# A shared stage that normalises its rows in place on ScalarE, takes its roots from GpSimd and splits its weights on VectorE

## The chip, the core and the metric

The kernel runs on one core of one Trainium2 chip. The metric is the device time of one execution in microseconds. Engines are named as in the profile: PE is TensorE's matmul, PEld its weight load, DVE is VectorE, ACT is ScalarE, POOL is GpSimd, SP is SyncE.

## The reference

The input `x` has 4 x 1024 tokens of 256 channels. Cut to what is computed:

```python
xn = layernorm(x)                                   # no weights, eps 1e-5
xt = layernorm(xn, ln_w, ln_b); x_prev = shift xt by one token
K, V = (xt*m + x_prev*(1-m)) @ W.T                  # m, W of their own
R = sigmoid(the same with mr, Wr)
S = scan(state*decay + K) over the tokens
s = xn + (R * ((S*first + K) * V)) @ Wo.T
logits = xn @ router.T                              # 8 experts, top 2 in 1 of 2 groups
routed = sum of the 2 chosen experts, each silu(x@g)*(x@u) @ d, weighted
shared = (silu(xn @ sw_gate) * (xn @ sw_up)) @ sw_down
out = x + s * silu(routed + shared)
```

## The kernel before

The 4096 tokens are 32 tiles of 128 rows, in 8 groups of 4 tiles (512 tokens). Products that need precision are split in a high and a low part (`hi` is the value cast to fp32r, `lo` the rest) and made of three matmuls. There are four stages: the shared stage (norms, shared expert, router logits), the routing with the start of the time mix, the time mix, and the experts with the gated sum. Only the shared stage is changed, and what the later stages wait for from it.

**Loads.** SP's queue issues `x` in four parts of 8 tiles, with the shared expert's weights behind the first, then `wk_wo` (to `attn_stage`), the experts' weights in two parts and `wr_wv`.

**Norms.** VectorE takes `bn_stats` of each tile (`statistics`), works out mean and variance for a range of tiles in small linked operations, each of which waits for the one before (`first_norm`), has ScalarE take a square root (`root`), and makes a reciprocal and one Newton step (`inverse_root`). It does so for tiles 0 to 7 and then for tiles 8 to 31. `second_norm` gives the scale of the second layernorm for all tiles. VectorE then writes normalised rows to a ring of 8 tiles, `x_norm` (`set_xn`, L790), two groups ahead, and ScalarE copies them back to `rows` (`keep_rows`, L459).

**One group g in steady state.** TensorE: transposes of group g+1 (L1045), the 12 matmuls of gate and up (`gate_up`), the four of the logits (L1078, L1079), the 12 of `down` of group g-1, and four small transposes of the logits (`turn_logits`, L1089). ScalarE: `t_hi` (L454, the high part of the transposed input), `keep_rows`, SiLU (L463), `expert_hi` (L466, high part of one expert's weights), `h_hi` (L470), `shared_store` (L487, the output of `down`). VectorE: `t_lo` (L796), half of `set_xn`, `set_h` (L804), `keep_logits` (L817, copies the logits out of PSUM for `turn_logits`), the other half of `set_xn`, `h_lo` (L810), `read_logits` (L823, L825). GpSimd: the low part of one expert's weights (L342). Groups 2 to 5 are a hardware loop of two groups, the others are written out, and group 0 and 1 have an order of their own in which `gate_up(1)` comes ahead of the transposes of group 2.

The stage ends for VectorE with the sigmoid of the logits (ScalarE, L510), after which it picks the experts (L655 on), and for ScalarE with `set_z` (L516).

Of the kernel before, what the change touches and what calls it, by code (L numbers as in the profile page):

```python
# [64 lines left out]

def run_steps(step, after=None):

    for s in range(SORTED_TILES + DEPTH):
        step(s)
        if after:  # L70
            after(s)


def gated_time_mix_kernel(nc, x, vectors, bias, router, wk_wo, wr_wv, expert_w, out):
# [6 lines left out]
    with ExitStack() as ctx:  # L81
# [44 lines left out]
        weight2 = sb("weight2", [P, TILES])  # L126
        my_place = sb("my_place", [P, SORTED_TILES])
# [58 lines left out]
        x_norm = xring[:, :, 0:C]  # L186
# [22 lines left out]
        var_eps, root_set, norm_set = sem("var_eps"), sem("root_set"), sem("norm_set")  # L209
        rstd2_set = sem("rstd2_set")  # L210
# [105 lines left out]
        def _(pool):  # L316
# [13 lines left out]
            for e in range(EXPERTS):  # L330
# [4 lines left out]
            pool.wait_ge(shared_hi_set, 1)  # L335
            nc.gpsimd.tensor_tensor(wx_lo[:, SHARED], stage[:, SHARED], f32(wx_hi[:, SHARED]),
                                    ALU.subtract).then_inc(shared_w_set, 1)
            pool.wait_ge(attn_hi_set, 1)
            nc.gpsimd.tensor_tensor(wa_lo[:], attn_stage, f32(wa_hi[:]), ALU.subtract).then_inc(attn_lo_set, 1)
            with pool.Fori(0, EXPERTS) as e:  # L340
                pool.wait_ge(experts_hi_set, e + 1)
                nc.gpsimd.tensor_tensor(wx_lo[:, ds(e, 1)], stage[:, ds(e, 1)],  # L342
                                        f32(wx_hi[:, ds(e, 1)]), ALU.subtract).then_inc(experts_lo_set, 1)
# [46 lines left out]
            pool.wait_ge(rows_kept, GROUPS)  # L390
# [43 lines left out]
        def _(act):  # L434
            act.dma_start(vec[:], vectors).then_inc(vec_in, 16)
            act.dma_start(bias_sb[:], bias).then_inc(vec_in, 16)
# [3 lines left out]
            act.wait_ge(vec_in, 32)  # L440
# [3 lines left out]
            def root(n, tiles):  # L444
                act.wait_ge(var_eps, n)
                nc.scalar.activation(tmp_b[:, tiles], tmp_a[:, tiles], ACT.Sqrt).then_inc(root_set, 1)

            act.wait_ge(shared_in, 16)
            nc.scalar.copy(wx_hi[:, SHARED], stage[:, SHARED]).then_inc(shared_hi_set, 1)
            root(1, slice(0, TILES // 4))  # L450
# [14 lines left out]
            def expert_hi(e):  # L465
                nc.scalar.copy(wx_hi[:, ds(e, 1)], stage[:, ds(e, 1)]).then_inc(experts_hi_set, 1)  # L466
# [23 lines left out]
            keep_rows(0, 0)  # L490
            set_silu(0)
            t_hi(1, 1)
            h_hi(0, 0)
            act.wait_ge(attn_in, 16)
            nc.scalar.copy(wa_hi[:], attn_stage).then_inc(attn_hi_set, 1)
            root(2, slice(TILES // 4, TILES))
            act.wait_ge(experts_in, 32)
            expert_hi(0)
            shared_group(1, 1)
            with act.Fori(0, (GROUPS - 4) // 2) as k:  # L500
                shared_group(2 * k + 2, 0)
                shared_group(2 * k + 3, 1)
            shared_group(GROUPS - 2, 0)
            root(3, slice(0, TILES))
            shared_group(GROUPS - 1, 1, last_=True)

# [58 lines left out]
            act.wait_ge(rows_kept, GROUPS)  # L565
# [78 lines left out]
        def route(dve, link, meanwhile):  # L644
# [9 lines left out]
            dve.wait_ge(vec_in, 32)  # L654
# [81 lines left out]
        def _(dve):  # L736
# [9 lines left out]
            def statistics(c):  # L746

                dve.wait_ge(x_in[c], 16)
                for t in range(c * TILES // 4, (c + 1) * TILES // 4):
                    nc.vector.bn_stats(stats[:, t, :], rows[:, t, 0:C]).then_inc(norm_set, 1)  # L750

            def inverse_root(to, tiles, n):
# [3 lines left out]
                link(nc.vector.reciprocal(to, b))  # L756
# [573 lines left out]
```

## Time and profile before

| | |
|---|---|
| Time, median of 3 runs | 424.78 us (424.3 to 425.84) |
| Time of the profiled execution | 424.06 us |
| Span of the profiled execution, first to last instruction | 422.2 us |
| Busy: PE, DVE, ACT, POOL | 290.9, 335.7, 204.0, 234.1 us |
| Mean granted TensorE clock | 0.873 |

The span is what the trace covers; 1.9 us of the execution's time lie around it. Busy time is that in which an engine executes. The granted clock is a share of 2.4 GHz.

### The profile page before, as it was taken

To read this page: it belongs to the slowest core of one execution; us is meant where nothing else is said; L and a number is where in the kernel's file an instruction comes from. 1 tells how busy PE (TensorE), PEld (TensorE's weight loads), DVE (VectorE), ACT (ScalarE), POOL (GpSimd) and SP (SyncE) were. 2 spreads that over 40 slices of the span, in tenths; PEclk is the share of its full clock that TensorE was granted. 3 is DMA by queue.
4 is the path that set the end of the run, shared out by engine and by line. 5 is a ranking of instruction groups with operands and counts; after the bars stand their busy time and mean duration, and the time that the engine had idled before them with its cause. 6 is when DMAs were issued, how large, how long until landed. Compare 5 with 4: busy or idle time off the path is not lost.

```text
span 422.2 us, 6591 instructions
## 1 busy us (share of the span) xinstructions
PE 290.9 (69%) x1667; PEld 229.7 (54%) x1667; DVE 335.7 (80%) x716; ACT 204.0 (48%) x462; POOL 234.1 (55%) x213
## 2 busy tenths in 40 slices
PE   0365799973758887987989699999999996000000
PEld 0244677762526555655655389999999996000000
DVE  3767677769999999999999628887887875299981
ACT  3441667685325435444422256666666664253530
POOL 2112231312768978878788526666666667056761
PEclk9996699995699999999999879999999999555555
DMA  7989970000022121121112416777777662798122
GB/s 256 395 313 268 315 191 1 0 2 0 0 75 76 51 87 52 63 75 63 63 71 74 125 34 166 216 233 218 225 229 222 210 195 99 248 389 309 66 83 99
DMA packets 44142, 61.82 MB, mean 146 GB/s; under 512 B 4557, under 2 KB 35280, under 8 KB 43856
## 3 DMA queue, kind: packets, MB, share of 16 engines
q1 hardware_dynamic: 37152, 44.59, 34.3%
q0 software_dynamic: 6528, 16.86, 10.8%
q8 instruction: 14, 0.23, 0.2%
q14 instruction: 16, 0.13, 0.1%
q10 hardware_dynamic: 432, 0.02, 0.1%
HBM read 30.90 MB, written 31.60 MB: 148 GB/s over the span
## 4 chain that ended last, share of the span: by engine, by line
DVE 40%; PE 40%; issue 8%; ACT 4%; DMA 4%; POOL 1%; DVEq 0%; POOLq 0%; SPq 0%
PE bank L1036 10%; PE bank L1038 9%; PE bank L1037 9%; DVE xring L998 6%; DVE scratch L909 5%; DVE xring L874 4%; PE bank L1260 4%; DVE scratch L923 3%; PE bank L1155 2%; PE bank L1045 2%; DVE scratch L874 2%; DVE mid_lo L913 2%; DVE xring L790 2%; PE bank L1279 2%; DVE stats L750 2%
## 5 line engine op out<-in xcount | busy, mean ns | idle before, releaser
L411 POOL DMA_INDIRECT expert_rows<-scratch,dest x72 | 70.9, 985 | 38.2 <-issue 24.3
L399 POOL DMA_INDIRECT sorted_rows<-rows,place x64 | 71.1, 1110 | 22.0 <-issue 21.1
L1155 PE MATMUL bank<-xring,wa 128*128 128x512 f32 x128 | 61.0, 610 | 8.2 <-DVE xring L874 7.4
L1036 PE MATMUL bank<-wx_hi,in_hi 128*128 x144 | 46.9, 326 | 0.3 <-DVE in_lo L964 0.3
L964 DVE TENSOR_TENSOR in_lo<-bank,in_hi 128x256 fp32r<-128x256 f32 x72 | 30.4, 422 | 14.6 <-ACT in_hi L599 13.0
L1038 PE MATMUL bank<-wx_hi,in_lo 128*128 x144 | 40.7, 282 | 0.0
L1155 PEld LDWEIGHTS bank<-xring,wa 128*128 128x128 f32 x128 | 23.6, 194 | 31.3 <-issue 21.3
L1037 PE MATMUL bank<-wx_lo,in_hi 128*128 x144 | 40.6, 282 | 0.0
L342 POOL TENSOR_TENSOR wx_lo<-scratch,wx_hi x8 | 15.0, 1878 | 45.3 <-ACT wx_hi L466 45.3
L1036 PE MATMUL bank<-wx_hi,mid_hi 128*128 (+1 forms) x104 | 36.4, 350 | 1.7 <-DVE mid_lo L810 1.5
L599 ACT CAST in_hi<-bank 128x256 fp32r<-128x256 f32 x72 | 27.1, 376 | 13.1 <-PE bank L1260 13.1
L970 DVE TENSOR_TENSOR scratch<-bank,scratch 128x128 f32<-128x128 f32 x72 | 21.0, 291 | 13.8 <-ACT scratch L604 6.9
L604 ACT ACTIVATE scratch<-bank 128x128 f32<-128x128 f32 x72 | 20.0, 278 | 24.0 <-PE bank L1038 24.0
L1260 PE MATMUL bank<-ident,xring 128*128 128x128 f32 x144 | 28.2, 278 | 3.8 <-DMA xring<-sorted_rows 2.8
L1038 PE MATMUL bank<-wx_hi,mid_lo 128*128 (+1 forms) x104 | 30.3, 291 | 0.0
L1037 PE MATMUL bank<-wx_lo,mid_hi 128*128 (+1 forms) x104 | 30.0, 289 | 0.0
L1036 PE MATMUL bank<-wa_hi,mid_hi 128*128 128x256 f32 x64 | 22.7, 355 | 10.0 <-DVE mid_lo L913 10.0
L1036 PEld LDWEIGHTS bank<-wx_hi,in_hi 128*128 128x128 f32 x144 | 27.1, 188 | 1.7 <-issue 0.7
L1037 PEld LDWEIGHTS bank<-wx_lo,in_hi 128*128 128x128 f32 x144 | 27.3, 190 | 0.1
L1038 PEld LDWEIGHTS bank<-wx_hi,in_lo 128*128 128x128 f32 x144 | 27.1, 188 | 0.0
L1045 PE MATMUL bank<-ident,xring 128*128 128x128 f32 x64 | 11.2, 333 | 22.6 <-DVE xring L790 22.6
L909 DVE TENSOR_TENSOR scratch<-scratch 128x512 f32<-128x512 f32 x16 | 24.6, 1577 | 0.0
(184 smaller groups left out, 901.3 us busy)
## 6 DMA issues: line engine op xcount, KB each, us to landing
sorted_rows<-pad_row SPq DMA_DIRECT2D x1, 9288.0 KB, 34.7
xring<-sorted_rows SPq DMA_DIRECT2D x72, 129.0 KB, 2.2
rows<-x SPq DMA_DIRECT2D x4, 1024.0 KB, 10.2
wx_hi<-expert_rows SPq DMA_DIRECT2D x4, 1024.0 KB, 12.1
wx_lo<-expert_rows SPq DMA_DIRECT2D x4, 1024.0 KB, 13.4
scratch<-expert_w SPq DMA_DIRECT2D x2, 1536.0 KB, 12.4
scratch<-x SPq DMA_DIRECT2D x5, 512.0 KB
out<-scratch SPq DMA_DIRECT2D x5, 512.0 KB, 2.9
```

Of the source, the lines that this page charges most:

```text
L399: nc.gpsimd.indirect_dma_start(sorted_rows, bass.IndirectOffsetOnAxis(ap=place[:, t:t + 1], axis=0), rows[:, t, :], None).then_inc(scatter ...
L411: nc.gpsimd.indirect_dma_start(expert_rows, bass.IndirectOffsetOnAxis(ap=dest[:, r:r + 1], axis=0), yring[:, r % YRING, :], None, bounds_c ...
L599: nc.scalar.copy(in_hi[:, u % 2, 0:C], bank[:, u % 2, 0:C]).then_inc(e_hi_set, 1)
L874: nc.vector.scalar_tensor_tensor(to[:, cols], diff[b][:, cols], vec[:, which, k:k + 1], xt[b][:, k, 0:GROUP], ALU.mult, ALU.add).then_inc( ...
L909: nc.vector.tensor_tensor(rwkv[:, cols], rwkv[:, cols], r_gate[:, cols], ALU.mult).then_inc(rwkv_set, 1)
L964: nc.vector.tensor_tensor(in_lo[:, u % 2, 0:C], bank[:, u % 2, 0:C], f32(in_hi[:, u % 2, 0:C]), ALU.subtract).then_inc(e_lo_set, 1)
L998: nc.vector.scalar_tensor_tensor(acc[b][:, t, :], y_slots[b][:, n, t, C:2 * C], weight2[:, g * GT + t:g * GT + t + 1], acc[b][:, t, :], AL ...
L1036: nc.tensor.matmul(out_ap, hi_l, hi_r, start=first_, stop=False)
L1037: nc.tensor.matmul(out_ap, hi_l, lo_r, start=False, stop=False)
L1038: return nc.tensor.matmul(out_ap, lo_l, hi_r, start=False, stop=last_)
L1155: mm = nc.tensor.matmul(bank[:, bank_no, :], wa[:, w, k, d * P:(d + 1) * P], mixed[:, k * GROUP:(k + 1) * GROUP], start=k == 0, stop=k == ...
L1260: mm = nc.tensor.transpose(bank[:, u % 2, k * P:(k + 1) * P], xring[:, slot, k * P:(k + 1) * P], ident[:])
```

## The change

- The parts of `x` are of 4, 4, 8 and 16 tiles (`CHUNKS`), and so are the ranges of `first_norm`.
- ScalarE's `root` and VectorE's reciprocal go; GpSimd raises variance plus epsilon to the power -0.5 (`root`, `ALU.pow`), and the Newton step stays. `first_norm` has fewer operations, and one more at its end gives `shift`, -mean times the inverse root.
- `set_xn` is ScalarE's: four Identity activations of 128x256 for each group, with `rstd` as scale and `shift` as bias, in place in `rows`. The ring `x_norm`, VectorE's `set_xn` and `keep_rows` go, and the transposes read `rows`.
- The low parts of all weights (shared, attention, experts) are made by VectorE in place of GpSimd.
- `keep_logits` is ScalarE's, behind SiLU. `expert_hi` comes last in a group.
- All groups have one order on every engine and are written out, with no hardware loop. The statistics of tiles 8 to 31 stand in groups 0 to 2, `second_norm` in group 4.
- `vec_in` no longer covers the bias, and each part of the experts' weights has a semaphore.

```diff
+CHUNKS = [(0, 4), (4, 8), (8, 16), (16, 32)]
+def shifts_of(g):
+    return next(c + 1 for c, (_, end) in enumerate(CHUNKS) if (g + 1) * GT <= end)
...
+        shift = weight1[:]
...
-            for c in range(4):
-                n = TILES // 4
-                sp.dma_start(rows[:, c * n:(c + 1) * n, 0:C], x_tiles[:, c * n:(c + 1) * n, :]).then_inc(x_in[c], 16)
+            for c, (start_, end) in enumerate(CHUNKS):
+                sp.dma_start(rows[:, start_:end, 0:C], x_tiles[:, start_:end, :]).then_inc(x_in[c], 16)
...
-                sp.dma_start(stage[:, e:e + 4], expert_w[:, e:e + 4]).then_inc(experts_in, 16)
+                sp.dma_start(stage[:, e:e + 4], expert_w[:, e:e + 4]).then_inc(experts_in[e // 4], 16)
...
+            def root(to, of, tiles, n):
+                pool.wait_ge(var_set, n)
+                nc.gpsimd.tensor_tensor(to[:, tiles], of[:, tiles], to[:, tiles], ALU.pow).then_inc(root_set, 1)
+            for to in (rstd, rstd2):
+                nc.gpsimd.memset(to[:], -0.5).then_inc(half_set, 1)
+            pool.wait_ge(half_set, 2)
+            for c, (start_, end) in enumerate(CHUNKS):
+                root(rstd, tmp_a, slice(start_, end), c + 1)
+            root(rstd2, tmp_a, slice(0, TILES), len(CHUNKS) + 1)
...
+            def set_xn(g):
+                act.wait_ge(shift_set, shifts_of(g))
+                for t in range(g * GT, (g + 1) * GT):
+                    nc.scalar.activation(rows[:, t, 0:C], rows[:, t, 0:C], ACT.Identity, bias=shift[:, t:t + 1],
+                                         scale=rstd[:, t:t + 1]).then_inc(xn_set, 1)
             def t_hi(g, b):
...
-            def keep_rows(g, b):
-                act.wait_ge(xn_set, g * GT + GT)
-                nc.scalar.copy(rows[:, ds(g * GT, GT), 0:C], x_norm[:, b * GT:(b + 1) * GT, :]).then_inc(rows_kept, 1)
             def set_silu(g):
...
-                nc.scalar.copy(wx_hi[:, ds(e, 1)], stage[:, ds(e, 1)]).then_inc(experts_hi_set, 1)
+                if e % 4 == 0:
+                    act.wait_ge(experts_in[e // 4], 16)
+                nc.scalar.copy(wx_hi[:, e], stage[:, e]).then_inc(experts_hi_set, 1)
+            def keep_logits(g):
+                act.wait_ge(logit_done, g + 1)
+                if g >= 1:
+                    act.wait_ge(logit_turned, g)
+                nc.scalar.copy(logit_rows, bank[0:2 * EXPERTS, 4, :]).then_inc(logit_kept, 1)
             def h_hi(g, b):
...
-            def shared_group(g, b, last_=False):
-                if not last_:
-                    act.wait_ge(logit_done, g)
-                    act.wait_ge(up_done, g)
+            def shared_group(g):
+                b = g % 2
+                if g + 1 < GROUPS:
                     t_hi(g + 1, 1 - b)
-                keep_rows(g, b)
-                act.wait_ge(h_set, g)
+                if g + 2 < GROUPS:
+                    set_xn(g + 2)
+                if g >= 1:
+                    act.wait_ge(h_set, g)
                 set_silu(g)
+                keep_logits(g)
+                h_hi(g, b)
+                if g == 0:
+                    act.wait_ge(attn_in, 16)
+                    nc.scalar.copy(wa_hi[:], attn_stage).then_inc(attn_hi_set, 1)
+                else:
+                    shared_store(g - 1)
                 expert_hi(g)
-                h_hi(g, b)
-                shared_store(g - 1)
             def shared_store(g):
...
+            set_xn(0)
+            act.wait_ge(shared_in, 16)
+            nc.scalar.copy(wx_hi[:, SHARED], stage[:, SHARED]).then_inc(shared_hi_set, 1)
             t_hi(0, 0)
...
+            set_xn(1)
+            for g in range(GROUPS):
+                shared_group(g)
...
-            def statistics(c):
-                dve.wait_ge(x_in[c], 16)
-                for t in range(c * TILES // 4, (c + 1) * TILES // 4):
+            def statistics(first_, end):
+                for c, (start_, _) in enumerate(CHUNKS):
+                    if start_ == first_:
+                        dve.wait_ge(x_in[c], 16)
+                for t in range(first_, end):
...
-                link(nc.vector.reciprocal(to, b))
...
+            def first_norm(c):
+                start_, end = CHUNKS[c]
+                dve.wait_ge(norm_set, end)
+                tiles = slice(start_, end)
+                a, b, halves = tmp_a[:, tiles], tmp_b[:, tiles], stats[:, tiles]
+                nc.vector.tensor_tensor(mean[:, tiles], halves[:, :, 1], halves[:, :, 4], ALU.add).then_inc(dve_step, 1)
+                nc.vector.tensor_tensor(a, halves[:, :, 1], halves[:, :, 4], ALU.subtract).then_inc(dve_step, 1)
+                steps[0] += 2
+                link(nc.vector.tensor_tensor(b, halves[:, :, 2], halves[:, :, 5], ALU.add))
+                link(nc.vector.scalar_tensor_tensor(a, a, 0.25, a, ALU.mult, ALU.mult))
                 link(nc.vector.scalar_tensor_tensor(var[:, tiles], b, 1.0 / C, a, ALU.mult, ALU.add))
-                nc.vector.tensor_scalar(a, var[:, tiles], LN_EPS, None, ALU.add).then_inc(var_eps, 1)
-                inverse_root(rstd, tiles, n)
+                nc.vector.tensor_scalar(a, var[:, tiles], LN_EPS, None, ALU.add).then_inc(var_set, 1)
+                inverse_root(rstd, tiles, c + 1)
+                nc.vector.scalar_tensor_tensor(shift[:, tiles], mean[:, tiles], -0.5, rstd[:, tiles],
+                                               ALU.mult, ALU.mult).then_inc(shift_set, 1)
             def second_norm():
...
-                nc.vector.tensor_scalar(tmp_a[:], tmp_a[:], LN_EPS, None, ALU.add).then_inc(var_eps, 1)
-                inverse_root(rstd2, slice(0, TILES), 3)
+                nc.vector.tensor_scalar(tmp_a[:], tmp_a[:], LN_EPS, None, ALU.add).then_inc(var_set, 1)
+                inverse_root(rstd2, slice(0, TILES), len(CHUNKS) + 1)
                 dve.sem_inc(rstd2_set, 1)
...
+            def expert_lo(e):
+                dve.wait_ge(experts_hi_set, e + 1)
+                nc.vector.tensor_tensor(wx_lo[:, e], stage[:, e], f32(wx_hi[:, e]),
+                                        ALU.subtract).then_inc(experts_lo_set, 1)
...
-            def keep_logits(g, first_=False):
-                dve.wait_ge(logit_done, g + 1)
-                if not first_:
-                    dve.wait_ge(logit_turned, g)
-                nc.vector.tensor_copy(logit_rows, bank[0:2 * EXPERTS, 4, :]).then_inc(logit_kept, 1)
             def read_logits(g):
...
-            def shared_group(g, b, last_=False, xn_ahead=True):
-                if not last_:
-                    dve.wait_ge(logit_done, g)
-                    dve.wait_ge(up_done, g)
+            def shared_group(g):
+                b = g % 2
+                if g + 1 < GROUPS:
                     t_lo(g + 1, 1 - b)
...
+                if g == 0:
+                    statistics(8, 16)
+                    first_norm(2)
+                elif g <= 2:
+                    statistics(8 + 8 * g, 16 + 8 * g)
+                    if g == 2:
+                        first_norm(3)
+                set_h(g, g == 0)
+                if g == 4:
+                    second_norm()
+                if g >= 1:
+                    expert_lo(g - 1)
+                h_lo(g, b, g == 0)
                 read_logits(g)
-            statistics(0)
-            first_norm(slice(0, TILES // 4), 1)
-            set_xn(0, 0, reused=False)
-            set_xn(1, 1, reused=False)
+                if g == 0:
+                    dve.wait_ge(attn_hi_set, 1)
+                    nc.vector.tensor_tensor(wa_lo[:], attn_stage, f32(wa_hi[:]), ALU.subtract).then_inc(attn_lo_set, 1)
+            statistics(0, 4)
+            first_norm(0)
+            statistics(4, 8)
+            first_norm(1)
+            dve.wait_ge(shared_hi_set, 1)
+            nc.vector.tensor_tensor(wx_lo[:, SHARED], stage[:, SHARED], f32(wx_hi[:, SHARED]),
+                                    ALU.subtract).then_inc(shared_w_set, 1)
...
+            for g in range(GROUPS):
+                shared_group(g)
+            expert_lo(EXPERTS - 1)
...
-                                                 x_norm[:, b * GT + t, k * P:(k + 1) * P], ident[:])
+                                                 rows[:, g * GT + t, k * P:(k + 1) * P], ident[:])
...
-            def shared_group(g, b, last_=False):
-                if not last_:
+            def shared_group(g):
+                b = g % 2
+                if g + 1 < GROUPS:
                     next_transposes(g, b)
-                next_gate_up(g, b)
-                logits(g, b)
-                down(g - 1, 1 - b)
-                turn_logits(g)
+                if g >= 1:
+                    next_gate_up(g, b)
+                else:
+                    pe.wait_ge(shared_w_set, 2)
+                    gate_up(g, b)
+                logits(g, b, g == 0)
+                if g >= 1:
+                    down(g - 1, 1 - b)
+                turn_logits(g, g == 0)
             transposes(0, 0)
...
+            for g in range(GROUPS):
+                shared_group(g)
             down(GROUPS - 1, 1)
```

## Rows read from the trace of the kernel before

**Rows 1.** Busy time by stage, with granted clock.

```profile
0.00:49.20 49.20, 20.59 (x77) 15.39 (x77) 32.92 (x87) 19.81 (x24) 10.49 (x26) 0.89 0.97 312
49.20:84.40 35.20, 34.22 (x200) 27.71 (x200) 24.99 (x47) 23.33 (x30) 9.23 (x5) 0.95 0.33 85
84.40:93.70 9.30, 6.57 (x40) 5.21 (x39) 5.90 (x17) 9.12 (x11) 1.80 (x1) 0.98 0.00 0
```

**Rows 2.** VectorE in order of time, first 17 us: start, length, what.

```profile
6.59 2.71 DVE L750 BATCH_NORM_STATS2 stats<-rows 128x6 f32<-128x256 f32 x8 [6.59 <-DMA rows<-x]
...
10.35 1.80 DVE L771 TENSOR_TENSOR tmp_b<-stats 128x8 f32<-128x8 f32 x1
...
12.83 0.20 DVE L756 RECIPROCAL rstd<-tmp_b 128x8 f32<-128x8 f32 x1 [0.27 <-ACT tmp_b L446]
...
13.68 0.17 DVE L760 TENSOR_TENSOR rstd<-rstd,tmp_b 128x8 f32<-128x8 f32 x1
13.88 2.67 DVE L790 TENSOR_SCALAR xring<-rows,mean,rstd 128x256 f32<-128x256 f32 x8
```

**Rows 3.** GpSimd in order of time, 10 to 13 us.

```profile
10.33 1.80 POOL L336 TENSOR_TENSOR wx_lo<-scratch,wx_hi 128x768 fp32r<-128x768 f32 x1 [7.17 <-ACT wx_hi L449]
```

**Rows 4.** TensorE in order of time.

```profile
19.80 0.76 PE L1036 MATMUL bank<-in_hi,wx_hi 128*128 128x512 f32 x1 [2.45 <-DVE in_lo L796]
...
25.05 0.44 PE L1078 MATMUL bank<-in_hi,wr 128*16 128x512 f32 x1
...
39.63 1.94 PE L1045 MATMUL bank<-ident,xring 128*128 128x128 f32 x8 [4.38 <-DVE xring L790]
...
49.20 1.97 PE L1045 MATMUL bank<-ident,xring 128*128 128x128 f32 x8 [1.79 <-DVE xring L790]
...
57.22 1.09 PE L1045 MATMUL bank<-ident,xring 128*128 128x128 f32 x8
...
64.11 1.09 PE L1045 MATMUL bank<-ident,xring 128*128 128x128 f32 x8 [0.28 <-DVE xring L790]
...
77.98 1.06 PE L1045 MATMUL bank<-ident,xring 128*128 128x128 f32 x8 [0.40 <-DVE xring L790]
```

**Rows 5.** ScalarE in order of time, the stage's end.

```profile
85.26 1.28 ACT L446 ACT_TABLE_LOAD   x1
...
87.74 1.28 ACT L463 ACT_TABLE_LOAD   x1
89.03 0.60 ACT L463 ACTIVATE scratch<-bank 128x512 f32<-128x512 f32 x1
...
93.26 0.42 ACT L510 ACTIVATE scratch<-scratch 128x256 f32<-128x256 f32 x1
```

**Rows 6.** Groups of instructions by form: count, busy us, mean ns, idle before.

```profile
L454 ACT CAST in_hi<-bank 128x1024 fp32r<-128x1024 f32 x8 | 8.1, 1013 | 19.7 <-PE bank L1045 19.7
L463 ACT ACTIVATE scratch<-bank 128x512 f32<-128x512 f32 x8 | 4.8, 599 | 2.2 <-PE bank L1038 2.1
L466 ACT CAST wx_hi<-scratch 128x768 fp32r<-128x768 f32 x4 | 3.3, 822 | 0.0
L521 ACT ACTIVATE scratch<-bank,vec 128x512 f32<-128x512 f32 x16 | 11.6, 774 | 14.0 <-PE bank L1134 14.0
L796 DVE TENSOR_TENSOR in_lo<-bank,in_hi 128x1024 fp32r<-128x1024 f32 x8 | 9.8, 1220 | 11.2 <-ACT in_hi L454 11.2
L382 POOL TENSOR_TENSOR chosen_scores<-chosen_scores 128x32 f32<-128x32 f32 x1 | 0.3, 252 | 0.1
L429 POOL TENSOR_TENSOR wa<-wa,rows 128x1024 f32<-128x1024 f32 x1 | 3.0, 3025 | 2.1 <-DVE rows L1013 2.1
```

**Rows 7.** ScalarE in order of time, `set_z` of group 0.

```profile
96.53 1.71 ACT L516 ACTIVATE scratch<-rows,rstd 128x256 f32<-128x256 f32 x4
```

**Rows 8.** DMA of the first 50 us: rate in 40 slices of 1.25 us, and one issue.

```profile
GB/s 0 67 239 369 376 281 349 310 374 361 353 347 374 439 442 423 433 423 423 377 279 7 278 348 349 342 314 261 273 255 225 293 234 261 349 329 337 334 334 301
vec<-vectors ACTq DMA_DIRECT2D x1, 7.0 KB, 4.0
```

More of the change, by code:

```diff
@@ L185, in gated_time_mix_kernel @@
         acc = [xring_flat[:, b * GK:(b + 1) * GK].rearrange("p (t c) -> p t c", t=GT) for b in range(2)]
-        x_norm = xring[:, :, 0:C]
         bank = ctx.enter_context(nc.psum_tensor("bank", [P, 8, GROUP], F32))
-        x_in = [sem(f"x_in{c}") for c in range(4)]
-        rows_kept = sem("rows_kept")
+        x_in = [sem(f"x_in{c}") for c in range(len(CHUNKS))]
+        bias_in = sem("bias_in")
         vec_in, router_in, shared_in = sem("vec_in"), sem("router_in"), sem("shared_in")
-        attn_in, experts_in, wa_in = sem("attn_in"), sem("experts_in"), sem("wa_in")
+        attn_in, wa_in = sem("attn_in"), sem("wa_in")
+        experts_in = [sem(f"experts_in{n}") for n in range(EXPERTS // 4)]
         pads_out = sem("pads_out")
@@ L333, in _ @@
             nc.gpsimd.memset(keep[:, :, 0:1], 0.0).then_inc(table_set, 1)
[L335 to L343, printed above, removed]
+            def root(to, of, tiles, n):
[7 more added lines that the diff above has]
+            root(rstd2, tmp_a, slice(0, TILES), len(CHUNKS) + 1)
             def difference(g):
@@ L435, in _ @@
             act.dma_start(vec[:], vectors).then_inc(vec_in, 16)
-            act.dma_start(bias_sb[:], bias).then_inc(vec_in, 16)
+            act.dma_start(bias_sb[:], bias).then_inc(bias_in, 16)
             act.dma_start(router_f[:], router).then_inc(router_in, 16)
             act.sem_inc(down_free, 1)
-            act.wait_ge(vec_in, 32)
+            act.wait_ge(vec_in, 16)
             nc.scalar.activation(decay[:], vec[:, v_decay, :], ACT.Sigmoid).then_inc(params_set, 1)
             nc.scalar.activation(first[:], vec[:, v_first, :], ACT.Exp).then_inc(params_set, 1)
[L444 to L450, printed above, removed]
+            def set_xn(g):
[3 more added lines that the diff above has]
+                                         scale=rstd[:, t:t + 1]).then_inc(xn_set, 1)
             def t_hi(g, b):
@@ L486, in shared_store @@
                 act.wait_ge(attn_lo_set, 1)
-                nc.scalar.copy(shared_out[:, ds(g * GT * C, GT * C)], bank[:, 5:7, :]).then_inc(down_free, 1)
+                nc.scalar.copy(shared_out[:, g * GT * C:(g + 1) * GT * C], bank[:, 5:7, :]).then_inc(down_free, 1)
+            set_xn(0)
+            act.wait_ge(shared_in, 16)
+            nc.scalar.copy(wx_hi[:, SHARED], stage[:, SHARED]).then_inc(shared_hi_set, 1)
             t_hi(0, 0)
[L490 to L505, printed above, removed]
+            set_xn(1)
+            for g in range(GROUPS):
+                shared_group(g)
             act.wait_ge(logit_read, GROUPS)
@@ L779, in second_norm @@
                 link(nc.vector.tensor_tensor(tmp_a[:], tmp_a[:], rstd[:], ALU.mult))
-                nc.vector.tensor_scalar(tmp_a[:], tmp_a[:], LN_EPS, None, ALU.add).then_inc(var_eps, 1)
-                inverse_root(rstd2, slice(0, TILES), 3)
+                nc.vector.tensor_scalar(tmp_a[:], tmp_a[:], LN_EPS, None, ALU.add).then_inc(var_set, 1)
+                inverse_root(rstd2, slice(0, TILES), len(CHUNKS) + 1)
                 dve.sem_inc(rstd2_set, 1)
-            def set_xn(g, b, tiles=range(GT), reused=True):
-                if reused:
-                    dve.wait_ge(t_done, g - 1)
-                    dve.wait_ge(rows_kept, g - 1)
-                for t in tiles:
-                    nc.vector.tensor_scalar(x_norm[:, b * GT + t, :], rows[:, g * GT + t, 0:C],
-                                            mean[:, ds(g * GT + t, 1)], rstd[:, ds(g * GT + t, 1)],
-                                            ALU.subtract, ALU.mult).then_inc(xn_set, 1)
+            def expert_lo(e):
+                dve.wait_ge(experts_hi_set, e + 1)
+                nc.vector.tensor_tensor(wx_lo[:, e], stage[:, e], f32(wx_hi[:, e]),
+                                        ALU.subtract).then_inc(experts_lo_set, 1)
             def t_lo(g, b):
@@ L851, in _ @@
             t_lo(0, 0)
-            statistics(1)
-            set_h(0, True)
-            keep_logits(0, True)
-            statistics(2)
-            t_lo(1, 1)
-            statistics(3)
-            first_norm(slice(TILES // 4, TILES), 2)
-            set_xn(2, 0)
-            h_lo(0, 0, True)
-            read_logits(0)
-            shared_group(1, 1)
-            with dve.Fori(0, (GROUPS - 4) // 2) as k:
-                shared_group(2 * k + 2, 0)
-                shared_group(2 * k + 3, 1)
-            shared_group(GROUPS - 2, 0, xn_ahead=False)
-            second_norm()
-            shared_group(GROUPS - 1, 1, last_=True, xn_ahead=False)
+            for g in range(GROUPS):
+                shared_group(g)
+            expert_lo(EXPERTS - 1)
             def mixture(to, done, which, g, b):
```

43 lines of the change are left out of this document (6 added, 37 removed).

## The prediction

> **What bounds the kernel now.** I read first the busy times by stage [rows 1], to see how much of the span the change can touch at all: 93.7 of 422.2 us. What comes behind is the same code, led by VectorE, and should move with the stage's end. In the stage's three stretches no engine leads throughout: VectorE works 32.9 of the first 49.2 us, TensorE 34.2 of the next 35.2, and ScalarE 9.1 of the last 9.3. So each stretch has its own limit, and the orders in time show which.
>
> Start: the chain of waits runs through VectorE's norm [rows 2]. The first 1 MB part of x lands at 6.59, the normalising starts at 13.88, of which one small addition alone took 1.80 us. GpSimd began a subtraction of 1.80 us at 10.33 [rows 3], and the addition began at 10.35 and ended with it: VectorE was held by GpSimd. Then the second norm over 24 tiles stands ahead of the transposes of group 2, which begin at 39.63 after an idle time of 4.38; those of group 3 begin at 49.20 [rows 4], at the low clock (1.97 us for eight, against 1.09 later).
> Middle: transposes start at 57.22 and 64.11, a period of 6.9, of which 0.28 to 0.40 is a wait for VectorE's normalising [rows 4]. TensorE needs 6.9 - 0.3 = 6.6 by itself.
> End: ScalarE loads the Sqrt table, comes back to SiLU's with another load, and runs SiLU of group 7 at 89.03 only; the sigmoid that releases the routing is at 93.26 [rows 5].
>
> **The change, part by part.** I write a schedule of the new order, with durations from the rows, and compare its milestones with the same ones of before. An instruction that waits holds all behind it on its engine.
>
> First part: 0.5 MB. By the rates [rows 8] 0.38 MB had been moved at 3.75 us and 0.84 at 5.0, so 1.05 MB was through by about 5.6 and was seen at 6.59, 1 us later. 0.52 MB is through at 4.15, so I take 5.2. Bounds: 4.8 (a 7 KB load needed 4.0 from its issue at 0.8) and 6.6 (no gain).
>
> Norm of 4 tiles: statistics at 2.71/8 = 0.34 a tile, 1.4. A linked operation starts 0.20 after the one before (13.68 to 13.88, [rows 2]). Ahead of the root there are six, two of them not linked (0.1 each): 0.95. Behind it four linked and the shift: 1.0.
>
> The root as a power on GpSimd: no row shows one. From below it is 0.25 (a GpSimd operation on 128x32, [rows 6]), from above 3.0 (its dearest elementwise one, 128x1024). It is nearest to the small one in size, but a power is worth many additions; I take 0.7, 0.7, 0.9 and 1.3 us for 4, 4, 8 and 16 columns, plus 0.1 for the hand-overs, an estimate that these rows only bracket. VectorE waits it out with everything behind it, as it waited for ScalarE before (0.27, [rows 2]).
> The Trainium skill (GPSIMD Engine Reference, section Engine selection) speaks against such a move: elementwise work belongs on VectorE, about twice as fast on two inputs. Its factor would leave the small powers under 1 us and the sum as it is.
>
> ScalarE's set_xn: four multiplications of 128x256 with a pointer as scale took 1.71 [rows 7]. An activation of 128x512 with two pointers took 0.774 against 0.599 with none [rows 6], so one more pointer adds 0.09: 2.05 for four.
>
> Weight splits on VectorE: 768 columns at the 1.22 for 1024 [rows 6] make 0.95. ScalarE's keep_logits is a 512-column copy, 0.6 like SiLU.
>
> Schedule of the start. Part in 5.2; norm(0) done 5.2+1.4+0.95+0.8+1.0 = 9.35. ScalarE normalises until 11.4, transposes at the low clock until 13.4 (1.94, [rows 4]), t_hi until 14.4. VectorE: norm(1) until 9.35+1.4+2.75 = 13.5, shared split and router until 14.8, t_lo(0) until 16.0. ScalarE has set_xn(1) done at 16.5, and that releases transposes(1): until 18.5. t_hi(1) and t_lo(1): 20.8. Only now come the statistics of 8 tiles, because they stand behind t_lo(1) in VectorE's queue: 23.5; norm(2) 0.95+1.0+1.05 = 3.0: 26.5. Then on ScalarE set_xn(2) 2.05, SiLU's table 1.28, SiLU 0.6, keep_logits 0.6: 31.1. TensorE's small transposes 0.4; transposes(2) start at 31.5, against 39.63.
> Gate and up of group 0 lie under VectorE's norm(2). TensorE idles from about 24 to 31, and after 4.4 us of idling it was at the low clock (1.94, [rows 4]), so group 1 starts low. Such a group took 8.0 (49.20 to 57.22), where the clock came back after some 3 us; from 19.80 it took 5.25 to come back (25.05), and that would make 8.9. I take 8.6. Transposes(3): 40.1 against 49.20, 9.1 us ahead.
> Group 2: transposes until 41.2, t_hi(3) behind shared_store and expert_hi until 42.6, t_lo(3) 43.8, statistics of 8 tiles 46.5, norm(3) 3.4 with its 1.3 for the power: 49.9; set_xn(4), SiLU, keep_logits 3.25: 53.2; transposes(4) at 53.6 against 57.22. So 5.5 of the 9.1 us are given back: the last norm now stands in the middle of the pipeline and TensorE waits from 46.7 on. Group 3 again starts low, 8.6: transposes(5) at 62.2 against 64.11, 1.9 ahead.
>
> Middle: from here the period is TensorE's 6.6, if ScalarE keeps up. It issues per group t_hi 1.0, set_xn 2.05, SiLU 0.6, keep_logits 0.6, h_hi 0.6, store 1.0, expert_hi 0.8 = 6.65 if each ran alone, 6.1 with the 0.1 by which successive ones overlap (4 x 0.499 would be 2.0, took 1.71). It fits barely. Two periods: transposes(7) at 75.4 against 77.98, 2.6 ahead. VectorE loses set_xn and gains a split of about the same cost, off the path.
> second_norm waits for a power of 32 columns behind set_h(4); h_lo(4) and read_logits(4) queue behind it, and TensorE wants them in down(4), about 5 us later: a power up to 3 us costs nothing, and what is over costs one to one.
>
> End: gate_up(7) at 82.0; gate, up and logits 3.75 and keep_logits 0.6: 86.4; down(6) done at 87.2, its store 88.3, expert_hi 89.1 (now ahead of the sigmoid), table 1.28, sigmoid at 90.4 against 93.26: 2.9 ahead. VectorE's split of expert 7 ends at about 90.1, just under that. Two of the table loads that go, the Sqrt one and the return to SiLU, stood on the end's path, and the sum has them at their 1.28 [rows 5].
> The Trainium skill (ScalarE: Activation LUTs, section What ACT_TABLE_LOAD costs) adds a drain of about 1.4 us to each switch. The load at 87.74 ended at 89.02 and SiLU began at 89.03, so the trace shows none; by the page two more such drains would be gained at the end and the sum would be near 417.
>
> Sum: 424.06 - 2.9 = 421.2 for the profiled execution, which lies 0.7 under the median of the runs shown; against that median, 421.9. I say 421.6.
>
> **The rivals.** About 2.1 us (0.5%) is what a measurement tells from no change.
> (a) Forecast: the start is won, half of it given back in group 2, net -2 to -5. For it: the 1.80 and the idle times before transposes.
> (b) The power is dear, slower. Its place is the four powers in series on the path (norm 0 to 3), counted at 3.6 together; the mechanism decides from 6.5 together, 1.6 each, where the gain is gone. At the 3.0 bound they are 12: +8.4, 430 us, and still more if the cost goes with the columns beyond that. For it: a power has no cheap form; against it: 4 to 16 columns are little.
> (c) ScalarE becomes the bound of the middle: 6.1 of 6.6 us. Were each of its groups 7.2 long, five periods lose 3 us and nothing is left: 424.5, no change. For it: keep_logits and set_xn stand ahead of what TensorE waits for; against: its queue has no more than one wait in a row.
> (d) Better: powers at 0.25 (-2.6) and a clock back after 3 us in both low groups (-1.2), a first part as early as it can: 417 or less.
> (e) The first part lands no earlier: +1.4, 423.0, within (a)'s and (c)'s range.
>
> **How the numbers follow.** (a) and (e) 0.50, (b) 0.20, (c) 0.14, (d) 0.16. Faster by over 0.5% is (d) and three quarters of (a): 0.53. No change is (c) and the rest of (a), less some of both that turns slower: 0.24. Slower 0.23. Low end 415.5: (d) with a spare of 1.5. High end 428: powers of some 2.2 each (+5.2) on top of the sum, with the clock at its worse. Beyond lies the 3.0 case, a good tenth. The forecast's own range is 418 to 423.
>
> **What would show it.** First bn_stats at 5.2; normalising at 9.4; POOL's power rows under 1.5 us; transposes(2), (3), (4) near 31.5, 40 and 53.6 with waits of 5 to 7 us ahead of (2) and (4); a period of 6.6 from group 4 on with no idle before T; the sigmoid near 90.4 and the rest as long as before (93.26 to the end). The forecast is wrong if a power takes over 1.6, if ScalarE's rows in groups 4 to 6 have no idle, or if TensorE waits for keep_logits there.

## Result and profile after

The changed kernel is slower: 428.22 us median of 18 runs (424.99 to 431.02) against 425.23 (424.22 to 426.8), a ratio of 1.0073 with a 95% interval of 1.0047 to 1.0099. Its runs spread over 6 us where those of before spread over 2.6; the profiled execution, 431.02, is the slowest of them, 2.8 us above the median, so a loss read from its rows can be larger than the one between medians.

GpSimd in order of time, the five powers of the kernel after:

```profile
7.03 1.05 POOL L345 TENSOR_TENSOR rstd<-tmp_a,rstd 128x4 f32<-128x4 f32 x1 [3.75 <-DVE tmp_a L781]
11.42 1.02 POOL L345 TENSOR_TENSOR rstd<-tmp_a,rstd 128x4 f32<-128x4 f32 x1 [3.33 <-DVE tmp_a L781]
24.36 1.64 POOL L345 TENSOR_TENSOR rstd<-tmp_a,rstd 128x8 f32<-128x8 f32 x1 [11.92 <-DVE tmp_a L781]
48.66 2.90 POOL L345 TENSOR_TENSOR rstd<-tmp_a,rstd 128x16 f32<-128x16 f32 x1 [22.67 <-DVE tmp_a L781]
71.49 5.43 POOL L345 TENSOR_TENSOR rstd<-tmp_a,rstd 128x32 f32<-128x32 f32 x1 [19.93 <-DVE tmp_a L790]
```

From 4 to 32 columns the cost grows by (5.43 - 1.05)/28 = 0.16 us a column, on 0.4 fixed. VectorE waited for each one to its end, as its rows show:

```profile
4.53 1.41 DVE L758 BATCH_NORM_STATS2 stats<-rows 128x6 f32<-128x256 f32 x4 [4.53 <-DMA rows<-x]
...
51.59 0.17 DVE L764 TENSOR_TENSOR tmp_b<-rstd 128x16 f32<-128x16 f32 x1 [3.01 <-POOL rstd L345]
...
76.95 0.19 DVE L764 TENSOR_TENSOR tmp_b<-rstd 128x32 f32<-128x32 f32 x1 [5.54 <-POOL rstd L345]
...
78.82 0.68 DVE L815 TENSOR_TENSOR mid_lo<-scratch,mid_hi 128x512 fp32r<-128x512 f32 x1
```

The first part landed at 4.53, and the first root was ready by 9 us; that answers to [rows 2]. The last line is h_lo(4), queued behind the last power and a weight split. TensorE in order of time, where [rows 4] stood before (transposes of groups 2 and 4, `down(4)`, transposes of group 7):

```profile
31.62 0.57 PE L1083 MATMUL bank<-ident,diff_odd 16*128 16x16 f32 x4 [8.42 <-ACT diff_odd L476]
32.13 1.97 PE L1039 MATMUL bank<-ident,rows 128*128 128x128 f32 x8
...
41.25 1.09 PE L1039 MATMUL bank<-ident,rows 128*128 128x128 f32 x8
...
55.80 0.58 PE L1083 MATMUL bank<-ident,diff_odd 16*128 16x16 f32 x4 [8.30 <-ACT diff_odd L476]
56.31 1.97 PE L1039 MATMUL bank<-ident,rows 128*128 128x128 f32 x8
...
79.61 0.55 PE L1030 MATMUL bank<-wx_hi,mid_hi 128*128 128x256 f32 x1 [2.99 <-issue]
...
82.97 1.97 PE L1039 MATMUL bank<-ident,rows 128*128 128x128 f32 x8
```

Three holes, stretches in which TensorE waits: 8.4 us before transposes(2), 8.3 before transposes(4), 3.0 in the middle of group 5. After each the transposes take 1.97 us in place of 1.09: the lower of the two clock levels (from 79.6 to 85.0 us the granted clock is 0.50, from 71.8 to 76.6 it is 1.00). Transposes(3) start at 41.25, 8.0 us earlier than before (49.20), but transposes(4) at 56.31 are only 0.9 ahead of 57.22, and those of group 7 at 82.97 are 5.0 behind 77.98. ScalarE's rows, answering to [rows 5] and [rows 7]:

```profile
9.11 2.08 ACT L456 ACTIVATE rows<-rows,weight,rstd 128x256 f32<-128x256 f32 x4 [3.58 <-DVE weight L783]
...
97.94 1.28 ACT L516 ACT_TABLE_LOAD   x1
99.23 0.42 ACT L516 ACTIVATE scratch<-scratch 128x256 f32<-128x256 f32 x1
```

The sigmoid that releases the routing starts at 99.23 against 93.26, 6.0 later. What follows it is 330.0 us long (span 429.2) against 328.9.

### The profile page after: what moved, and what is told of

The parts are those of the page before. It is cut to its first block, busy times and chain, and to the rows that moved or that the text cites. A ratio compares the mean times of both kernels' runs of the same rounds, so it can differ in the third digit from the quotient of the medians.

```text
span 429.2 us, 6455 instructions
## 1 busy us (share of the span) xinstructions
PE 291.3 (68%) x1667; PEld 230.5 (54%) x1667; DVE 323.6 (75%) x703; ACT 209.2 (49%) x486; POOL 227.3 (53%) x210
## 4 chain that ended last, share of the span: by engine, by line
PE 42%; DVE 35%; issue 8%; ACT 7%; DMA 3%; POOL 2%; POOLq 0%; DVEq 0%; SPq 0%; ACTq 0%
PE bank L1030 10%; PE bank L1031 9%; PE bank L1032 9%; DVE xring L992 5%; DVE scratch L903 4%; PE bank L1247 4%; DVE xring L868 4%; PE bank L1142 4%; PE bank L1039 3%; DVE scratch L917 3%; DVE mid_lo L907 2%; DVE scratch L868 2%; DMA wx_lo<-expert_rows 2%; PE bank L1266 2%; ACT rows L456 2%
## 5 line engine op out<-in xcount | busy, mean ns | idle before, releaser
L420 POOL DMA_INDIRECT expert_rows<-scratch,dest x72 | 70.0, 973 | 38.7 <-issue 22.4
L1142 PE MATMUL bank<-xring,wa 128*128 128x512 f32 x128 | 62.4, 622 | 8.5 <-DVE xring L868 7.7
L345 POOL TENSOR_TENSOR rstd<-tmp_a,rstd 128x4 f32<-128x4 f32 (+3 forms) x5 | 12.0, 2406 | 61.6 <-DVE tmp_a L781 41.7
L1247 PE MATMUL bank<-ident,xring 128*128 128x128 f32 x144 | 28.0, 276 | 3.8 <-DMA xring<-sorted_rows 3.0
L456 ACT ACTIVATE rows<-rows,weight,rstd 128x256 f32<-128x256 f32 x32 | 16.6, 592 | 20.2 <-DVE weight L783 20.2
L363 POOL TENSOR_TENSOR scratch<-scratch 128x1024 f32<-128x1024 f32 x4 | 8.1, 2018 | 30.7 <-ACT scratch L527 30.6
## 6 DMA issues: line engine op xcount, KB each, us to landing
wx_hi<-expert_rows SPq DMA_DIRECT2D x4, 1024.0 KB, 12.4
```

What stands on the lines that cost most here:

```text
L420: nc.gpsimd.indirect_dma_start(expert_rows, bass.IndirectOffsetOnAxis(ap=dest[:, r:r + 1], axis=0), yring[:, r % YRING, :], None, bounds_c ...
L456: nc.scalar.activation(rows[:, t, 0:C], rows[:, t, 0:C], ACT.Identity, bias=shift[:, t:t + 1], scale=rstd[:, t:t + 1]).then_inc(xn_set, 1)
L1142: mm = nc.tensor.matmul(bank[:, bank_no, :], wa[:, w, k, d * P:(d + 1) * P], mixed[:, k * GROUP:(k + 1) * GROUP], start=k == 0, stop=k == ...
L1247: mm = nc.tensor.transpose(bank[:, u % 2, k * P:(k + 1) * P], xring[:, slot, k * P:(k + 1) * P], ident[:])
```

## Experiments

Ratios are to the kernel before, timed on the same chip; a difference between two experiments is one of their ratios times 425, unless it is said to be read from profiles. The runs e1, e2, e3 and e5, those of e7 to e10, and those of e6, e12, e13 and a0 shared a chip each.

**e1: take the second root's result later.** `second_norm` is cut in front of `inverse_root`:

```diff
                 if g == 4:
                     second_norm()
+                if g == 6:
+                    second_norm_end()   # the Newton step and rstd2_set
```

> VectorE starts the power of 32 columns in group 4 as the changed kernel does, but takes its result (the Newton step) only in group 6, so it does not wait. Theory 1, VectorE's waiting is the cost: the 5.5 us wait goes, down(4) is on time, the period from transposes(6) to (7) falls from 11.2 to 6.6, and the time falls by 4 to 5 us against the changed kernel, to about 424. Rival, GpSimd holds VectorE all the same: the low parts of expert 3 and of h have two inputs in SBUF and start only when the power ends, as the addition at 10.35 did before; then h_lo(4) comes 1 us earlier at most and the time falls by 1 to 2 us, to about 427. The rows of VectorE at 71 to 77 us tell them apart.

424.82 us, ratio 0.9995 (0.9979 to 1.0011): the whole slowdown is gone, 3.3 us by the ratios, 4.5 against the changed kernel's rerun a0. The two profiled executions differ by more, 6.3 us of span (429.2 and 422.9), as that of the changed kernel is its slowest. TensorE, VectorE and GpSimd of e1 in order of time:

```profile
71.16 1.09 PE L1044 MATMUL bank<-ident,rows 128*128 128x128 f32 x8
77.68 1.09 PE L1044 MATMUL bank<-ident,rows 128*128 128x128 f32 x8
```

```profile
70.69 0.95 DVE L799 TENSOR_TENSOR wx_lo<-scratch,wx_hi 128x768 fp32r<-128x768 f32 x1
71.56 0.74 DVE L818 TENSOR_TENSOR mid_lo<-scratch,mid_hi 128x512 fp32r<-128x512 f32 x1
...
76.67 0.95 DVE L799 TENSOR_TENSOR wx_lo<-scratch,wx_hi 128x768 fp32r<-128x768 f32 x1
```

```profile
70.86 6.07 POOL L345 TENSOR_TENSOR rstd<-tmp_a,rstd 128x32 f32<-128x32 f32 x1 [19.75 <-DVE tmp_a L790]
```

The period is 6.5 with no low clock, and the rival is out. Of VectorE's operations with two inputs in SBUF the first was under way when the power began at 70.86, the other two began during it (the last in its final 0.26 us), and they took 0.95, 0.74 and 0.95 us where the power took 6.07. It was the wait, not a hold.

**e2: the second root left out**, a multiplication of 32 columns (0.25 us in its profile) in place of the power.

> The root of the second norm is left out: GpSimd multiplies the 32 columns in place of the power (0.43 us or less by the rows, against 5.43). It prices the last power alone, with nothing of it left to hold or to be waited for. Theory 1 (the powers are the cost): 5 us less than the changed kernel, near 423.5, and transposes(7) at about 78.5 against 83.0. Rival (the order of the first groups is the cost and the power hides behind down(3) and the ScalarE queue): 2 us or less.

424.35 us, ratio 0.9993 (0.9979 to 1.0007), the same as e1 within the intervals, and 3.4 us below the changed kernel where 5 were expected. So in e1, where nobody waits for it, the longest power costs nothing that can be measured, although it runs.

**e3: all five roots left out**, a multiplication for each (`ALU.pow` to `ALU.mult`).

> All five roots are left out: a multiplication of the same columns stands for each power (about 0.25 to 0.45 us against 1.04, 1.02, 1.64, 2.90 and 5.43). Theory 1: beside the 5 us of the last, the four on the path take 6.6 us and would take 1.3, so the time falls by 5 + 5.3 = 10 us, to 418, which is where the prediction's schedule comes out with cheap powers. Rival (a clock that falls anyway, and the order): no more than 6, 422 or above.

420.20 us, ratio 0.9893 (0.9867 to 0.9919), 4.3 below e2 and 7.7 below the changed kernel, which lies between the 10 expected and the rival's 6. In its profile GpSimd's five rows take 0.20 to 0.25 us. TensorE and ScalarE of e3:

```profile
37.99 1.09 PE L1039 MATMUL bank<-ident,rows 128*128 128x128 f32 x8
50.38 1.97 PE L1039 MATMUL bank<-ident,rows 128*128 128x128 f32 x8
```

```profile
86.64 0.42 ACT L516 ACTIVATE scratch<-scratch 128x256 f32<-128x256 f32 x1
```

Even with nearly free roots transposes(4) come 12.4 us after (3), at the low clock: of 11.2 us ahead of the kernel before at transposes(3) (37.99 against 49.20) the last norm in group 2 leaves 6.8 at (4) (50.38 against 57.22).

**e5: the first part of 8 tiles again**, `CHUNKS = [(0, 8), (8, 16), (16, 32)]`, one norm for the first.

> The changed kernel with the first part of 8 tiles again: parts and norms of 8, 8 and 16 tiles. The first part lands at 6.6 in place of 4.5; one norm of 8 columns (power 1.64) replaces two of 4 (1.04 and 1.02). The first set_xn starts at about 6.6+2.7+0.95+1.75+1.0 = 13.0 against 9.1, and t_lo(0) at 17.5 against 14.5, transposes(1) at 19 against 16.4. Theory: the short part is worth 2.5 us and the kernel is slower by that, near 430.5. Rival: the second power in series and the fixed operations of a norm (4.2 us a time) eat what the early landing gives, and the time is within 1 us of the changed kernel.

431.82 us, ratio 1.0186 (1.0133 to 1.024): 4.8 us slower than the changed kernel, 3.7 against its rerun a0, where 2.5 were expected. The intervals do not part these figures. GpSimd, TensorE (transposes of groups 2, 3 and 7) and ScalarE's sigmoid of e5:

```profile
10.57 1.68 POOL L345 TENSOR_TENSOR rstd<-tmp_a,rstd 128x8 f32<-128x8 f32 x1 [7.29 <-DVE tmp_a L781]
```

```profile
36.33 1.97 PE L1037 MATMUL bank<-ident,rows 128*128 128x128 f32 x8
44.21 1.09 PE L1037 MATMUL bank<-ident,rows 128*128 128x128 f32 x8
...
84.27 1.97 PE L1037 MATMUL bank<-ident,rows 128*128 128x128 f32 x8
```

```profile
100.58 0.42 ACT L516 ACTIVATE scratch<-scratch 128x256 f32<-128x256 f32 x1
```

The short part does what it should: in e5 set_xn(0) could start only behind a power that began at 10.57, and transposes(2) are 4.2 us later than in the changed kernel. In the profiles little of that arrives: 3.0 at transposes(3), 1.3 at (7) and 1.4 at the sigmoid (100.58 against 99.23). The rerun's profile (430.87) gives nearly the same milestones as the first. So 4.8 or 3.7 is the difference of medians, and why the profiled executions differ by less is open.

**e8: the norms out of the pipeline's middle**, on top of e1. Same instructions, another order in VectorE's queue:

```diff
             t_lo(0, 0)
+            statistics(8, 16)
+            first_norm(2)
...
                 if g == 0:
-                    statistics(8, 16)
-                    first_norm(2)
-                elif g <= 2:
-                    statistics(8 + 8 * g, 16 + 8 * g)
-                    if g == 2:
-                        first_norm(3)
+                    statistics(16, 24)
+                elif g == 1:
+                    statistics(24, 32)
                 set_h(g, g == 0)
+                if g == 1:
+                    first_norm(3)
```

> As e1 (second root's result taken in group 6), and the norms are taken out of the pipeline's middle: statistics and norm of tiles 8 to 15 stand ahead of t_lo(1), in VectorE's idle time from 15.7 to 19.5 us, statistics of 16 to 23 in group 0, those of 24 to 31 in group 1, and the norm of 16 to 31 behind set_h(1). Same instructions, other order. Theory 1, the powers are a cost because the order puts each into a wait of TensorE: transposes(2) at about 28 against 32.0, transposes(4) without the wait of 6 us ahead and at the full clock, near 42 to 45 against 55.9, and the time falls by 8 to 12 us against e1 (424.8), to 413 to 417. Rival: another wait (ScalarE's set_xn, table load and SiLU ahead of the logits' copy) takes their place, and no more than 4 us come.

409.90 us, ratio 0.9623 (0.9558 to 0.9688), 15.8 us below e1 and more than expected; the sigmoid starts 15.0 earlier (77.67 against 92.70). TensorE's transposes of groups 2 to 5, and VectorE and GpSimd at the last norm:

```profile
27.07 1.97 PE L1045 MATMUL bank<-ident,rows 128*128 128x128 f32 x8
36.25 1.09 PE L1045 MATMUL bank<-ident,rows 128*128 128x128 f32 x8
43.02 1.09 PE L1045 MATMUL bank<-ident,rows 128*128 128x128 f32 x8
49.61 1.09 PE L1045 MATMUL bank<-ident,rows 128*128 128x128 f32 x8
```

```profile
38.49 0.17 DVE L764 TENSOR_TENSOR tmp_b<-rstd 128x16 f32<-128x16 f32 x1 [3.01 <-POOL rstd L345]
```

```profile
35.56 2.90 POOL L345 TENSOR_TENSOR rstd<-tmp_a,rstd 128x16 f32<-128x16 f32 x1 [14.63 <-DVE tmp_a L781]
```

VectorE waits the same 3.01 us for the same power, but TensorE has gate_up(2) to do meanwhile: transposes(4) come 6.8 after (3) and not 15.1 after as in e1 (40.80 to 55.86), and in this execution the hole and its low clock before (4) are gone. This execution has a slow group 1 (27.07 to 36.25), long enough for the norm to lie under it; e6 below shows what is left of the hole without it.

**e12: only the first of e8's two moves.**

> Of the two moves of e8 the first alone: statistics and norm of tiles 8 to 15 ahead of t_lo(1); the norm of 16 to 31 stays in group 2. It parts e8's 15 us below e1. The move shortens the path to transposes(2) by 4.9 us (27.1 against 32.0 in the traces of e8 and e1), and the rest is the norm in group 2: expected 419.5 to 420.5. Rival: the early start is given back at the unmoved norm, no more than 2 us below e1.

419.55 us, ratio 0.9870 (0.9845 to 0.9895), as expected: 5.3 of e8's gain are the norm of tiles 8 to 15, the other 10.5 the norm of 16 to 31.

**e6: e8's order, the second root waited out in group 4 again.**

> The order of e8 with the second root waited out in group 4, as in the changed kernel. If the wait of 5.5 us costs the same wherever the pipeline stands, e6 is 4 to 5 us above e8 (409.9), so 414 to 415; and 13 to 14 below the changed kernel. Rival: with the norms early VectorE has more slack in group 4 and the wait costs 2 or less.

416.31 us, ratio 0.9794 (0.9767 to 0.982): 7.3 us above e8, with intervals that leave 4 to 10. TensorE of e6 (transposes of groups 2 and 3, `down(1)`, transposes of groups 4, 6 and 7):

```profile
26.95 1.09 PE L1040 MATMUL bank<-ident,rows 128*128 128x128 f32 x8
...
33.48 1.09 PE L1040 MATMUL bank<-ident,rows 128*128 128x128 f32 x8
...
40.98 0.36 PE L1031 MATMUL bank<-wx_hi,mid_hi 128*128 128x256 f32 x1 [2.44 <-issue]
...
43.28 1.97 PE L1040 MATMUL bank<-ident,rows 128*128 128x128 f32 x8
...
57.48 1.09 PE L1040 MATMUL bank<-ident,rows 128*128 128x128 f32 x8
...
67.94 1.88 PE L1040 MATMUL bank<-ident,rows 128*128 128x128 f32 x8
```

The wait costs at least as much as in the changed kernel: group 6 to group 7 is 10.5 us, against 6.5 in e8 (56.13 to 62.65). Up to group 4 the order is that of e8, and yet group 1 ran at the full clock here and took 6.5 us. Transposes(4) are no earlier for it (43.28 against 43.02), as `down(1)` waits 2.44 us for h_lo(1), which VectorE makes behind the norm. So e8's order still has the last norm on the path, only with a smaller hole.

**e9: normalising in place by VectorE**, on top of e1: `tensor_scalar` with multiply and add in `rows`, behind the norm of its tiles.

> As e1, but the rows are normalised in place by VectorE (four operations of 128x256, about 1.4 us) and not by ScalarE (2.08). On the path stand three of them (groups 0, 2, 4). Theory, ScalarE's longer operation is a small cost: 0.7 us each, 1 to 2 us faster than e1, unless VectorE's queue is full. Rival, ScalarE's part is what lets the norms of the next tiles run beside it: norm(1) starts 1.4 us later, and the time is that of e1 or up to 2 us more.

422.65 us, ratio 0.9944 (0.992 to 0.9969), 2.2 below e1, near the 1 to 2 expected: the move to ScalarE did not help in that order.

**e7: the kernel before, with the experts' splits on VectorE alone.**

```diff
+            def expert_lo(e):
+                dve.wait_ge(experts_hi_set, e + 1)
+                nc.vector.tensor_tensor(wx_lo[:, ds(e, 1)], stage[:, ds(e, 1)], f32(wx_hi[:, ds(e, 1)]),
+                                        ALU.subtract).then_inc(experts_lo_set, 1)
```

> The kernel before with one part of the change alone: the low parts of the eight experts' weights are made by VectorE (behind read_logits) in place of GpSimd. GpSimd then no longer holds VectorE: set_xn's second half goes from 1.39 to 0.74 us and the 1.86 of h_lo(7) to 0.7. Theory: 0.3 us for each of five groups and 1 at either end, 2 to 3 us faster than before, 422. Rival: VectorE's own 0.95 us per group fills the time ahead of the next t_lo and nothing is gained, within 1 us.

420.45 us, ratio 0.9897 (0.983 to 0.9964), 4.4 faster than before, where 2 to 3 were expected and the interval leaves 1.5 to 7. In the kernel before, h_lo(7) on VectorE began while GpSimd was at the split of the last expert, and ended 0.55 us behind it:

```profile
91.04 1.86 DVE L810 TENSOR_TENSOR mid_lo<-scratch,mid_hi 128x512 fp32r<-128x512 f32 x1
```

```profile
90.55 1.80 POOL L342 TENSOR_TENSOR wx_lo<-scratch,wx_hi  x1 [6.17 <-ACT wx_hi L466]
```

VectorE, TensorE and GpSimd of e7:

```profile
10.55 1.71 DVE L768 SCALAR_TENSOR_TENSOR var<-tmp_b,tmp_a 128x8 f32<-128x8 f32 x1
...
71.66 0.71 DVE L786 TENSOR_SCALAR xring<-rows,mean,rstd 128x256 f32 x2
...
86.03 0.69 DVE L806 TENSOR_TENSOR mid_lo<-scratch,mid_hi 128x512 fp32r<-128x512 f32 x1
```

```profile
59.70 1.09 PE L1048 MATMUL bank<-ident,xring 128*128 128x128 f32 x8
66.22 1.09 PE L1048 MATMUL bank<-ident,xring 128*128 128x128 f32 x8
```

```profile
10.44 1.80 POOL L336 TENSOR_TENSOR wx_lo<-scratch,wx_hi 128x768 fp32r<-128x768 f32 x1 [7.28 <-ACT wx_hi L445]
```

The period is 6.5 against 6.9, and the 1.86 of h_lo(7) is 0.69. The hold that is left, at 10.55, comes from the shared expert's split, which stays with GpSimd here.

**e10: e8 without the Newton step of the first norms; e13: e10 with SiLU and the logits' copy ahead of set_xn(2).** Both leave the Newton step out of the computation of `rstd`.

> As e8, and the Newton step behind the four powers of the first norm is left out, four linked operations of 0.2 us each, so 0.8 us per norm; the power's own result is used. If norms 0 and 1 are still in series on the path, 1.6 us less than e8, and up to 3.2 if all four are; if ScalarE or TensorE leads there by then, less than 0.5.

> As e10, and in group 0 ScalarE runs SiLU (with its table load, 1.28 us) and the copy of the logits ahead of set_xn(2), in the time in which it waits for the shift of tiles 8 to 15. Transposes(2) then wait for set_xn(2) alone: about 22.5 against 25.1, and the time is 2 us below e10 (407.3), about 405. Rival: gate_up(1) waits for h(0), which VectorE makes behind the statistics, and nothing is gained.

e10: 407.30 us, ratio 0.9584 (0.9522 to 0.9647), 1.7 below e8 by the ratios, which the intervals do not part; its transposes(2) start at 25.10 in place of 27.07 and at the full clock (1.09 us). e13: 406.45 us, ratio 0.9557 (0.9524 to 0.9591), the fastest run, but not told apart from e10, and the expectation fails: its transposes(2) start at 25.14, for the copy waits until 22.44 for the logits, and set_xn(2) behind it, as ScalarE's rows of e13 show.

```profile
22.44 0.58 ACT L476 COPY diff_odd<-bank 16x512 f32<-16x512 f32 x1 [1.79 <-PE bank L1081]
22.93 2.07 ACT L456 ACTIVATE rows<-rows,weight,rstd 128x256 f32<-128x256 f32 x4
```

**a0: the changed kernel once more.**

> The changed kernel itself beside the others, on the same chip: 427 to 429 us, slower than before by 0.5 to 1%, and a profile from which the clock's part in its spread of 6 us (425.0 to 431.0) can be read. If it falls at 425 here, the granted clock of groups 4 and 5 should be higher than in the profile of 431.

429.37 us, ratio 1.0100 (1.0061 to 1.014), so the slowdown repeats. It did not fall at 425 here, so the clock's part in the spread was not read off.

## Why the prediction was wrong

I forecast 421.6, faster by 0.8%; the kernel is slower by 0.7%, just outside the range of 415.5 to 428.0. What came is nearest to rival (b), at 0.20, but (b) accounts only for a part of it: its four powers, at 6.6 us, only use the gain up, and with the last wait taken away the kernel is indeed at 0.9995 (e1). The slowdown itself comes from the second root, which no rival priced.

- **What bounds the kernel before: right.** e7 gives 4.4 us for ending the holds by the experts' splits alone, the one at 10.35 staying; I had given them no price of their own.
- **First part:** 4.53, not 5.2. With what hangs on it it is worth 3.7 to 4.8 us between medians and 1.4 at the sigmoid of the profiles (e5).
- **The power on GpSimd: the term that failed.** I took 0.7, 0.7, 0.9 and 1.3, 3.6 together, near the lower bound because the tiles are small; they took 1.05, 1.02, 1.64 and 2.90, 6.6 together. That is the point of 6.5 from which (b) was to decide. e3 against e2 prices the four at 4.3 us in time, over multiplications in their place.
- **The second root: the step that failed.** I called 32 columns free up to 3 us and charged the rest one to one. It took 5.43, which by that rule costs 2.4. It cost 3.3 to 4.5 between medians (e1), with intervals that reach down to 2, and 6.5 in the profiles (sigmoid at 99.23 against 92.70). There the hole is 3.0 us, and the low clock behind it adds to it: down(4) and transposes(7) ran at half speed, and from transposes(6) to the sigmoid the changed kernel takes 5.9 us more than e1 (27.4 against 21.5). The rule had no term for the clock.
- **Schedule of the start: right in its order and nearly in its numbers.** Transposes(2) 31.5 forecast, 32.1 measured; (3) 40.1 and 41.25; (4) 53.6 and 56.3. Group periods after a hole 8.6 forecast, 9.1 and 9.0 measured. Part of this is luck: the load came 0.7 us earlier than forecast and the first two powers took 0.7 longer together.
- **set_xn on ScalarE:** 2.05 forecast, 2.08 measured. I did not ask what the move itself is worth; e9 says it is a loss of 2.2 us in the order of e1.
- **Middle:** a period of 6.6 with ScalarE just fitting; 6.5 measured (65.29 to 71.80 in the changed kernel, and in e1). Rival (c) is out.
- **The stage's end:** sigmoid at 90.4 forecast. With the wait taken away (e1) it starts at 92.70, with cheap roots at 86.64; in the changed kernel at 99.23. The end itself was right: from transposes(7) to the sigmoid 15.0 forecast, 15.0 in e1.
- **The rest of the kernel "as long as before": not quite.** From the sigmoid on e1 takes 422.9 - 92.7 = 330.2 and e3 417.3 - 86.6 = 330.7, against 328.9. In e3's time mix TensorE's mean clock was 0.95 (110.7 to 211.3 us) against 0.98 before (117.2 to 215). Why it shifts is open.
- **The table loads:** the loads that went stood at their own 1.28 us, as the sum had them. The changed kernel's at 97.94 ends at 99.22 and the sigmoid starts at 99.23, so here too the drain of the Trainium skill (ScalarE: Activation LUTs, section What ACT_TABLE_LOAD costs) does not show. The 417 that the prediction gave for two more drains is a slip: 421.2 less two of 1.4 is 418.4, an estimate with the figure of the Trainium skill.

What decides the sign is thus the cost of all five powers, and what decides the size of what was left to gain is the order: e8, with the same instructions, is 4.5% faster than the changed kernel by the ratios (0.9623/1.0073). My reading had seen the half given back in group 2, and not that it was a matter of the queue's order alone.

## What to carry to other kernels

A result that is not needed soon should be asked for on one engine and taken up later in its queue: a power of 5.4 us cost 3 to 7 us where VectorE waited for it at once, and one of 6.1 us nothing that could be measured where its Newton step stood two groups on. In a pipeline price a hole in TensorE's work with the low clock that can follow it: here 1.97 in place of 1.09 us for eight transposes, and 9 in place of 6.5 us for a group. It does not follow every hole alike: transposes(2) ran at the low clock behind 4.10 us of idling in e8, and at the full one behind 2.95 in e6. An operation that no row shows is not priced by its size alone: when its cost decides the sign, the chances should say so.

## What the hardware showed unexpectedly

- A power on GpSimd costs 0.4 us and 0.16 for each column of 128 partitions (1.05 at 4, 5.43 at 32), where a multiplication of 32 columns took 0.25. The Trainium skill (GPSIMD Engine Reference, section Engine selection) has GpSimd about twice as slow as VectorE in elementwise additions, multiplications and maxima of two inputs. The subtraction of 768 columns agrees, 1.80 us on GpSimd and 0.95 on VectorE; the power is about twenty times the multiplication on the same engine.
- The power did not hold VectorE: in e1 two operations with both inputs in SBUF that began during it ran in 0.74 and 0.95 us, and only the power grew, from 5.43 to 6.07. A GpSimd subtraction of 1.80 us held VectorE to its end [rows 2, 3]. The Trainium skill (SBUF — State Buffer, section Who interferes with whom) has the ports that VectorE and GpSimd share locked for a whole instruction; the subtraction agrees, the power does not.
